# Queries and latents as three single-pass products of rounded parts and remainders, columns of two batches kept

## The diff under test

Columns and weights are each split in two float32r parts: the value as rounded by a float32r write (`hi`), and the rest (`lo`). A product is then three products of parts, `w_hi x_lo + w_lo x_hi + w_hi x_hi`, each over both halves of the depth, six matmuls in the place of two float32 ones. ScalarE writes the `hi` part of the columns where it wrote `xn_t`; VectorE takes the remainder, out of the same bank, and it is this that now raises `columns_ready`. The columns of two batches are kept instead of four, which gives the place for both parts. The parts of the weights are made inside the first expert stage, from tile 20 on.

```diff
+WEIGHTS_AT = 20
...
+        xn_hi, xn_lo = (nc.alloc_sbuf_tensor_at(name, [P, 2, DC, SEQ], F32R, offset=arena_at + n * 2 * DC * SEQ * 4)
+                        for n, name in enumerate(("xn_hi", "xn_lo")))
...
+                if t in (WEIGHTS_AT, WEIGHTS_AT + 2):
+                    act_weights_hi(act, (t - WEIGHTS_AT) // 2)
+                if t == WEIGHTS_AT + 4:
+                    act_kvd_hi(act)
...
+                elif t in (WEIGHTS_AT + 1, WEIGHTS_AT + 3, WEIGHTS_AT + 5):
+                    dve_weights_lo(dve, (t - WEIGHTS_AT) // 2)
...
+        def split_product(bank, w_hi, w_lo, nb, a):
+
+            x_hi, x_lo = (x[:, nb % 2, :, a:a + HALF] for x in (xn_hi, xn_lo))
+            for w, x in ((w_hi, x_lo), (w_lo, x_hi), (w_hi, x_hi)):
+                for d in range(DC):
+                    last = nc.tensor.matmul(bank, w[:, d, :], x[:, d, :], start=(x is x_lo and d == 0),
+                                            stop=(w is w_hi and x is x_hi and d == DC - 1))
+            return last
...
         def pe_queries(pe, slot, c, tokens, bank):
 
-            for d in range(DC):
-                last = nc.tensor.matmul(bank, w_qk[:, d, slot, :], xn_t[:, d, ds(tokens, HALF)],
-                                        start=(d == 0), stop=(d == DC - 1))
-            last.then_inc(sem("q_made"), 1)
+            split_product(bank, w_qk_hi[:, :, slot, :], w_qk_lo[:, :, slot, :], tokens // SEQ, tokens % SEQ) \
+                .then_inc(sem("q_made"), 1)
...
         def act_columns(act, nb, i, bank):
             act.wait_ge(sem("rows_turned"), ROW_PAIRS * nb + i + 1)
             nc.scalar.activation(
-                xn_t[:, :, ds(nb * SEQ + i * 2 * P, 2 * P)].rearrange("p c (j n) -> p c j n", j=2),
-                bank.rearrange("p (j c n) -> p c j n", j=2, c=DC), ACT.Copy).then_inc(sem("columns_ready"), 1)
+                xn_hi[:, nb % 2, :, i * 2 * P:(i + 1) * 2 * P].rearrange("p c (j n) -> p c j n", j=2),
+                bank.rearrange("p (j c n) -> p c j n", j=2, c=DC), ACT.Copy).then_inc(sem("columns_hi"), 1)
+
+        def dve_columns(dve, nb, i, bank):
+
+            hi, lo = (x[:, nb % 2, :, i * 2 * P:(i + 1) * 2 * P].rearrange("p c (j n) -> p c j n", j=2)
+                      for x in (xn_hi, xn_lo))
+            dve.wait_ge(sem("columns_hi"), ROW_PAIRS * nb + i + 1)
+            nc.vector.tensor_tensor(lo, bank.rearrange("p (j c n) -> p c j n", j=2, c=DC), hi.bitcast(F32),
+                                    ALU.subtract).then_inc(sem("columns_ready"), 1)
 
         def pe_latents(pe, nb, j, bank):
-            for d in range(DC):
-                last = nc.tensor.matmul(bank, kvd[:, d, :], xn_t[:, d, ds(nb * SEQ + j * HALF, HALF)],
-                                        start=(d == 0), stop=(d == DC - 1))
-            last.then_inc(sem("lat_made"), 1)
+            split_product(bank, kvd_hi, kvd_lo, nb, j * HALF).then_inc(sem("lat_made"), 1)
...
             pe.wait_ge(sem("columns_ready"), ROW_PAIRS)
+            pe.wait_ge(sem("weights_lo"), DC + 1)
...
                 dve_norm_rows(dve, 0, i)
                 gathered(QT + i)
+                if i:
+                    dve_columns(dve, 0, i - 1, banks[i - 1])
+            dve_columns(dve, 0, ROW_PAIRS - 1, banks[ROW_PAIRS - 1])
...
+                        if not last_batch and p == 0 and d == 1:
+                            dve_columns(dve, b + 1, 1, ps_x[:, :])
...
                         pieces(half)
+                        if not last_batch and p == 0 and d < 3:
+                            dve_columns(dve, b + 1, (0, 2, 3)[d], ps_x[:, :])
```

More of the change, by code:

```diff
@@ L124, in build @@
         before_h = sb("before_h", [P, P], BF16)
+        arena_at = -(-nc.sbuf_base // 32) * 32
         arena_a = sb("arena_a", [P, DC * TOK])
+        xn_hi, xn_lo = (nc.alloc_sbuf_tensor_at(name, [P, 2, DC, SEQ], F32R, offset=arena_at + n * 2 * DC * SEQ * 4)
+                        for n, name in enumerate(("xn_hi", "xn_lo")))
         arena_b = sb("arena_b", [P, 8192])
@@ L135, in build @@
         keys_max_now = sb("keys_max_now", [P, SEQ], F32R)
+        w_qk_at = -(-nc.sbuf_base // 32) * 32
         w_qk = sb("w_qk", [P, DC, PAIRS, P])
+        w_qk_lo = nc.alloc_sbuf_tensor_at("w_qk_lo", [P, DC, PAIRS, P], F32R, offset=w_qk_at)
         w_vo = sb("w_vo", [P, PAIRS, D])
@@ L142, in build @@
         gate_c = sb("gate_c", [P, DC, QUAD])
+        kvd_at = -(-nc.sbuf_base // 32) * 32
         kvd = sb("kvd", [P, DC, P])
+        kvd_lo = nc.alloc_sbuf_tensor_at("kvd_lo", [P, DC, P], F32R, offset=kvd_at)
+        kvd_hi = sb("kvd_hi", [P, DC, P], F32R)
         stats = sb("stats", [P, NT, 6])
@@ L152, in build @@
         hot_late = sb("hot_late", [P, AHEAD + 1, EXPERTS], BF16)
+        hot_at = -(-nc.sbuf_base // 32) * 32
         hot_hi = sb("hot_hi", [P, 2, AHEAD, AHEAD_TILES], BF16)
         hot_id = sb("hot_id", [P, 2, AHEAD, 2, AHEAD_TILES], BF16)
+        w_qk_hi = nc.alloc_sbuf_tensor_at("w_qk_hi", [P, DC, PAIRS, P], F32R, offset=hot_at)
+        assert hot_at + DC * PAIRS * P * 4 <= nc.sbuf_base
         count_p = sb("count_p", [P, P])
@@ L165, in build @@
         shift_t = sb("shift_t", [QT, 2, P], F32R)
-        xn_t = arena_a[:, :].rearrange("p (c n) -> p c n", c=DC)
         gu_sb = arena_a[:, 0:4096].rearrange("p (e c n) -> p e c n", e=EXPERTS, c=DC)
@@ L1164, in dve_joined, with act_weights_hi, act_kvd_hi, dve_weights_lo @@
                 tile_stats(t, "att")
+        def split_product(bank, w_hi, w_lo, nb, a):
[5 more added lines that the diff above has]
+            return last
+        def act_weights_hi(act, d):
+            act.wait_ge(sem("fold_copied"), 2 * PAIRS)
+            act.wait_ge(sem("tokens_f1"), 2)
+            nc.scalar.activation(w_qk_hi[:, d, :, :], w_qk[:, d, :, :], ACT.Copy) \
+                .then_inc(sem("weights_hi"), 1)
+        def act_kvd_hi(act):
+            nc.scalar.activation(kvd_hi[:, :, :], kvd[:, :, :], ACT.Copy).then_inc(sem("weights_hi"), 1)
+        def dve_weights_lo(dve, n):
+            dve.wait_ge(sem("weights_hi"), n + 1)
+            w, lo, hi = ((w_qk[:, n, :, :], w_qk_lo[:, n, :, :], w_qk_hi[:, n, :, :]) if n < DC
+                         else (kvd[:, :, :], kvd_lo[:, :, :], kvd_hi[:, :, :]))
+            nc.vector.tensor_tensor(lo, w, hi.bitcast(F32), ALU.subtract).then_inc(sem("weights_lo"), 1)
         def pe_queries(pe, slot, c, tokens, bank):
-            for d in range(DC):
-                last = nc.tensor.matmul(bank, w_qk[:, d, slot, :], xn_t[:, d, ds(tokens, HALF)],
-                                        start=(d == 0), stop=(d == DC - 1))
-            last.then_inc(sem("q_made"), 1)
+            split_product(bank, w_qk_hi[:, :, slot, :], w_qk_lo[:, :, slot, :], tokens // SEQ, tokens % SEQ) \
+                .then_inc(sem("q_made"), 1)
         def act_queries(act, slot, c, n, bank):
```

## What the kernel has to compute

```python
def attn(x, Wq, Wkv_down, Wk_up, Wv_up, Wo):      # 4 batches, 1024 tokens, 256 wide, 8 heads of 64
    q = (x @ Wq.T).reshape(b, t, N_HEADS, HEAD_DIM)
    kv_latent = x @ Wkv_down.T                    # 64 wide
    k = (kv_latent @ Wk_up.T).reshape(b, t, N_HEADS, HEAD_DIM)
    v = (kv_latent @ Wv_up.T).reshape(b, t, N_HEADS, HEAD_DIM)
    attn = softmax(einsum('bqhd,bkhd->bhqk', q, k) * HEAD_DIM ** -0.5)
    return einsum('bhqk,bkhd->bqhd', attn, v).reshape(b, t, 512) @ Wo.T

x = x + 0.5 * ffn(layernorm(x), ...)              # 8 experts, one chosen per token
x = x + attn(layernorm(x), ...)
x = x + 0.5 * ffn(layernorm(x), ...)
```

## The kernel as it stood

| what | before |
|---|---|
| median of 3 runs | 1039.93 us (1039.77 to 1040.1) |
| the profiled execution's own time | 1042.67 us |
| its span | 1040.5 us |
| PE (TensorE matmul) busy | 952.0 us (91%) |
| PEld (TensorE weight loads) busy | 524.7 us (50%) |
| DVE (VectorE) busy | 710.9 us (68%) |
| ACT (ScalarE) busy | 464.6 us (45%) |
| POOL (GpSimd) busy | 687.4 us (66%) |
| chain that ended last | PE 66%, DVE 24%, POOL 2%, issue 2%, ACT 2%, DMA 2% |
| of it the queries (PE ps_x L1171) | 5% |
| of it the latents (PE ps_x L1263) | 1% |

### Profiler output for the unedited kernel

How to read it: one execution, slowest core, us unless ns; L and a number is a source line. 1 busy time by engine, 2 the same in 40 slices (tenths; PEclk the granted TensorE clock), 3 DMA queues, 4 the chain that set the end, 5 groups by cost and what they waited for, 6 DMA issues and landing times.

```text
span 1040.5 us, 14822 instructions
## 1 busy us (share of the span) xinstructions
PE 952.0 (91%) x5084; PEld 524.7 (50%) x5084; DVE 710.9 (68%) x1196; ACT 464.6 (45%) x767; POOL 687.4 (66%) x405
## 2 busy tenths in 40 slices
PE   5799786999899989999998999999999999987995
PEld 4488533444344554444446444444554444456884
DVE  5875687577777756677775477677666768866663
ACT  4474323444444344444442544344324444524663
POOL 1555610899989547767870777777547789764775
PEclk9999976999999999999999999999999999998998
DMA  9485520221212100000001000000100030015441
GB/s 331 134 218 174 163 100 1 67 52 42 67 16 77 71 1 1 1 1 1 1 1 71 1 1 1 1 1 1 72 1 1 1 122 1 1 58 173 140 141 54
DMA packets 41688, 61.52 MB, mean 59 GB/s; under 512 B 7115, under 2 KB 35279, under 8 KB 40593
## 3 DMA queue, kind: packets, MB, share of 16 engines
q1 hardware_dynamic: 23616, 31.26, 9.0%
q0 software_dynamic: 9024, 18.69, 7.0%
q10 hardware_dynamic: 8976, 10.63, 2.9%
HBM read 28.28 MB, written 26.64 MB: 53 GB/s over the span
## 4 chain that ended last, share of the span: by engine, by line
PE 66%; DVE 24%; POOL 2%; issue 2%; ACT 2%; DMA 2%; POOLq 0%; SPq 0%; DVEq 0%; ACTq 0%
PE ps_o L1397 15%; PE ps L1384 11%; DVE maxes L1197 10%; PE ps L1191 8%; PE ps L859 7%; DVE rows_store L1760 6%; PE ps_x L1171 5%; PE ps L1548 3%; PE ps_o L877 3%; PE ps_x L1419 3%; POOL arena_b L1881 2%; PE ps L843 2%; DMA x_res<-x_in 1%; PE ps_x L706 1%; PE ps_x L1263 1%
## 5 line engine op out<-in xcount | busy, mean ns | idle before, releaser
L1197 DVE TENSOR_REDUCE maxes<-ps 128x2 f32<-128x1024 f32 x256 | 310.7, 1217 | 189.0 <-PE ps L1191 188.4
L1881 POOL TENSOR_TENSOR arena_b<-arena_b 128x1024 f32<-128x1024 f32 x110 | 268.0, 2437 | 179.2 <-PE ps_o L1397 149.5
L1881 POOL TENSOR_TENSOR arena_b<-arena_b,hot_store 128x1024 f32<-128x1024 f32 x105 | 256.6, 2444 | 59.3 <-PE ps_o L1397 38.6
L1384 PE MATMUL ps<-q_split,keys_now 64*128 64x512 f32 x1536 | 206.4, 394 | 0.0
L1633 ACT ACTIVATE arena_b<-ps 128x1024 f32<-128x1024 f32 x144 | 143.3, 1023 | 100.9 <-PE ps L1384 100.9
L1384 PEld LDWEIGHTS ps<-q_split,keys_now 64*128 64x128 f32 x1536 | 146.2, 187 | 33.4 <-issue 1.6
L1397 PE MATMUL ps_o<-arena_b,latent_now 128*64 128x512 f32 x576 | 146.7, 606 | 0.4 <-ACT arena_b L1633 0.4
L1633 ACT ACTIVATE hot_store<-ps 128x1024 f32<-128x1024 f32 x112 | 111.9, 1022 | 57.8 <-PE ps L1384 57.8
L1760 DVE RECIPROCAL rows_store<-rows_store 128x256 f32<-128x256 f32 (+1 forms) x72 | 112.6, 1565 | 6.5 <-ACT rows_store L1644 6.5
L1397 PE MATMUL ps_o<-hot_store,latent_now 128*64 128x512 f32 x448 | 112.1, 603 | 0.0
L1191 PE MATMUL ps<-keys_max_now,q_split 64*128 64x512 f32 x384 | 94.0, 485 | 8.2 <-DVE maxes L1197 7.4
(11 more groups left out here) (289 smaller groups left out, 1138.1 us busy)
## 6 DMA issues: line engine op xcount, KB each, us to landing
sorted_y<-arena_b ACTq DMA_DIRECT2D x46, 128.0 KB, 2.9
x_res<-sorted_x SPq DMA_DIRECT2D x32, 130.0 KB, 2.7
x_res<-x_in SPq DMA_DIRECT2D x4, 1024.0 KB, 13.4
keys_now<-keys_next SPq DMA_DIRECT2D x4, 1024.0 KB, 4.6
sorted_x<-blank SPq DMA_DIRECT2D x2, 1560.0 KB, 6.4
scaled_x<-rows_store SPq DMA_DIRECT2D x12, 256.0 KB, 3.6
sorted_x<-blank SPq DMA_DIRECT2D x2, 1430.0 KB, 6.1
arena_a<-w_gu SPq DMA_DIRECT2D x1, 2048.0 KB, 15.5
```

The lines of the kernel that those rows point to most:

```text
L1197: nc.vector.tensor_reduce(maxes[:, 2 * m:2 * m + 2], bank[:, :, :], AX_X, ALU.max) \
L1384: last = nc.tensor.matmul(ps_s[n % 2][:, a, :], keys_now[h, key, k], query[h, p, q], start=False, stop=(kt >= KT - STRIDE and query is q_h ...
L1881: nc.gpsimd.tensor_tensor(t, t, prob(k, kt).rearrange("p a n -> p (a n)"), ALU.add) \
```

## Measured

About level: a run takes 0.48% less time than it did.

| | before | after |
|---|---|---|
| median of 8 runs each | 1039.85 us (1038.93 to 1041.63) | 1035.35 us (1034.03 to 1037.46) |
| ratio, with its 95% interval | | 0.9952 (0.994 to 0.9964) |
| the profiled execution's own time | 1042.67 us | 1035.63 us |
| its span | 1040.5 us | 1033.7 us |
| PE / PEld busy | 952.0 / 524.7 us | 936.9 / 538.5 us |

The kernel became faster by 0.5%, 5.0 us by the ratio (3.7 to 6.2 us). The two spans differ by more, 6.8 us, because the profiled execution of before was 2.8 us above its median and that of after 0.3 us above its own. So the traces place the difference well, and overstate its size by 2 us or so.

What follows compares the result with a forecast made beforehand. The prediction took TensorE to bound the kernel where the change acts. It summed 1039.9 - 15.6 (calls) + 2.5 (remainders on the path) + 0.3 to 1027 us, with a range from 1021 to 1035 us.

Steps and rivals of the forecast that it cites:

- TensorE bounds the kernel where the change acts: At the loop's 28 query and 6 latent calls, TensorE was taken as the bound, with a call of 1.91 us.
- A call gives 0.46 us back: In the loop, six float32r matmuls take about 1.45 us instead of 1.91; over 34 calls 15.6 us less.
- The remainder on the path costs 0.85 us in each of three batches, 2.5 us: In pair 0, VectorE's remainder (0.68 us) and a handover delay the third transposition, some 0.85 us a batch, 2.5 us.
- Ahead of the loop, gain and cost of 1.9 us cancel: Batch 0's latents and queries before the loop: fewer passes give about 1.9 us back, the last remainder takes as much.
- The weights' parts cost 0.5 us at most: Six short instructions in a stage that waits for TensorE make the weights' parts, at most 0.5 us.
- The way to a slower kernel, unhidden weight loads: Full-depth float32r weight loads don't hide; a call costs 2.1 us, the kernel 1049 us; slower by over 0.2%: chance 0.06.

## Afterwards

### Why the prediction was right in its direction and wrong in its size

The main cause of the measured outcome: a call (one product for queries or latents, two float32 matmuls before and six float32r ones after), on TensorE's critical path, fell from 1.91 to 1.59 us, 0.32 us each. With the float32 product put back alone the kernel took 1047.05 us, so the product as a whole gave 10.7 us. With VectorE's remainders of the columns left out it took 1030.91 us, so they took 5.1 us of it back (known to some 2.5 us each). The measured gain is 5.0 us (3.7 to 6.2); the forecast was 12.6 us, from 1039.9 to 1027 us.

- **TensorE bounds the kernel where the change acts.** Right in batches 1 to 3, where two matmuls taken out of each call on top of the change moved the time by 0.46 us a call, all of their 0.47 us. Only partly right in batch 0: there the same two matmuls moved it by 0.11 us a call, and with GpSimd's 16 gathers of 1.55 us (and their transfers) left out by 0.42 us. The chain of waits from 200 to 335 us says why: GpSimd's sums and gathers hold 63% of it with four matmuls a call, and none that shows without the gathers. With the six matmuls of the change they hold 17%, all of it behind 310 us. The saving of the product in batch 0 was 0.24 us a call, 2.4 instead of 3.2 us. The chain's share for the whole kernel (GpSimd 2%) had hidden this.
- **A call gives 0.46 us back.** This step failed, and it is the larger part of the miss: 0.32 us was measured. The price was taken as six steps of 0.23 us and 0.07 us for a first load. The steps were right, 0.235 us. The head was not: 0.18 us pass before the first matmul is under way, and its weight load starts only as the float32 matmuls of the values before it end. The old call has the same head, 1.91 less four record steps of 0.43 us, and it could have been read there. The real exchange is four steps of 0.43 us for six of 0.235 us, 1.72 for 1.41 us. Over 34 calls the 0.14 us too much makes 4.8 us, and batch 0 another 0.8 us. In the loop the forecast was 13.1 us less and the traces show 7.3 us less; these two terms are nearly the whole difference.
- **The remainder on the path costs 0.85 us in each of three batches, 2.5 us.** Right in place and nearly in size. With the remainders left out, batches 0, 1 and 2 were shorter by 0.84, 1.18 and 0.90 us, 2.9 us. The remainder itself kept TensorE idle for 0.73 us more. Not foreseen was that a second remainder also comes to stand on the chain, ahead of the transposition of the row maxima's shift, because both use the bank `ps_x`; it costs some 0.17 us more.
- **Ahead of the loop, gain and cost of 1.9 us cancel.** Right: in the traces the product gave 1.6 us there, the remainders took 2.0 us by the run without them and 1.5 us by the run with the float32 product put back, and the stretch as a whole changed by 0.1 us.
- **The weights' parts cost 0.5 us at most.** Not separated. The kernel's first 131 us were 0.6 us longer, but they vary by 1.7 us over the seven traces.
- **The way to a slower kernel, unhidden weight loads.** It did not come. Loads of full depth and 128 columns stood 0.235 us apart, one per matmul, and a call took 1.59 us. The 2.1 us of this rival had no row behind it.

So the remainders were forecast to cost 4.4 us (2.5 and 1.9) and measured as 5.1 us; the gain was forecast as 17.5 us (15.6 and 1.9) and measured as 10.7 us by the timed runs, 11.7 us by the traces.

The Trainium skill, "FP8 and Floating Point Precision", section "TensorE Precision Notes", counts a true FP32 product as four passes through the array. An estimate by that count alone: a call goes from eight passes to six, and with a pass at half of the float32 record's step of 0.43 us, 0.215 us, it would give back 0.43 us. The trace agrees with the count in kind, not in size: the six separate passes step at 0.235 us and not at 0.215 us, and 0.32 us came back.

The Trainium skill, "TensorE: Matmul & The Clock Gate", section "LDWEIGHTS (loading the stationary operand)", gives the time of a weight load as its columns over 1.2 in ns, whatever the depth; 128 columns make an estimate of 107 ns. The records show 0.19 us for a load, but two unhindered ones starting 0.11 us apart; loads of 64 and of 128 rows are equally long in them (0.19 us). That a load of full depth hides under a 512-column matmul, as the run shows, fits both.

What stays open is why a separate float32r matmul steps 0.02 us slower than a float32 pass. No run kept one matmul's weights in place for the next.

### What to carry to other kernels

Price a replaced piece of work against the piece it replaces, head included: split both into a head and a step (here 0.19 us and 0.43 us against 0.18 us and 0.235 us), because a head that stays is no gain. In float32 against three float32r products the margin is thin, a sixth of a call, so the subtraction that makes the remainders has to stay off the path: here it ate half of the gain, 2.9 us of it in the loop through one shared bank. And ask stage by stage what bounds: one batch of four is near GpSimd's limit, and when two more matmuls a call were taken out it passed on a quarter of what the others did.

### What the runs showed that was not expected

A short wait of TensorE can be followed by a lower clock, and the length of the wait alone does not decide it. In the trace of the kernel before, TensorE waited 2.25 us for GpSimd's sums and was busy in only 2.75 of the 5 us from 310 to 315 us. In the 5 us after, the mean granted clock was 0.71 of full speed, so for part of them it stood at the lower of its two levels (1.2 and 2.4 GHz). The same wait was followed by a lower clock with the float32 product put back (0.77 from 317 to 322 us) and with four matmuls a call (0.79 from 315 to 320 us). In the kernel after and in the one without remainders TensorE waited 2.27 and 2.26 us at the same place, and the clock stayed at 1.00. What decides it is open. The wait in TensorE's timeline and the window behind it, of the kernel before and of the kernel after (columns of the windows: stretch, length, busy time of PE, PEld, DVE, ACT and POOL, granted clock, DMA share, GB/s):

```profile
313.78 1.34 PE L1419 MATMUL ps_x<-arena_b,ones 128*64 128x512 f32 x4 [2.25 <-POOL arena_b L1881]
315.00:320.00 5.00, 5.00 (x27) 2.93 (x25) 3.22 (x5) 2.79 (x4) 4.73 (x3) 0.71 0.19 30
...
313.14 1.08 PE L1466 MATMUL ps_x<-arena_b,ones 128*64 128x512 f32 x4 [2.27 <-POOL arena_b L1935]
315.00:320.00 5.00, 4.99 (x33) 2.52 (x31) 4.40 (x4) 2.30 (x4) 4.76 (x2) 1.00 0.24 47
```

Between the same two VectorE instructions around this wait, 306.55 to 337.47 us before and 305.89 to 334.90 us after, the kernel before took 1.9 us longer, where two queries account for 0.6 us. In the stretch behind, up to the end of batch 0, 1.5 us of it are given back. So the figures for batch 0 alone carry some of this chance with them; those for batches 1 to 3 don't, as the clock was at 1.00 there.
